# A two-layer graph network on one core: the first segment scan ahead of statistics, biases and weights; second rows asked for by SyncE; last destination rows stored in slot 0 and fetched ahead of look-ups

**Trace summary.** How to read it: one execution, slowest core, us unless ns; L and a number is a source line. 1 busy time by engine, 2 the same in 40 slices (tenths; PEclk the granted TensorE clock), 3 DMA queues, 4 the chain that set the end, 5 groups by cost and what they waited for, 6 DMA issues and landing times.

```text
span 2877.5 us, 54519 instructions
## 1 busy us (share of the span) xinstructions
PE 2833.2 (98%) x18457; PEld 2578.1 (90%) x18457; DVE 2303.8 (80%) x4051; ACT 1953.6 (68%) x2994; POOL 1735.2 (60%) x1437
## 2 busy tenths in 40 slices
PE   8999999999999999999999999999999999999996
PEld 7999999999999999999988888888888888888885
DVE  7787878777777777777768888888888888888885
ACT  6666666666666666666657777777777776666765
POOL 6666666666666666666555666666666663444444
PEclk9999999999999999999999999999999999999998
DMA  5555555555555555555445545544554558766773
GB/s 180 176 189 174 191 171 193 169 195 167 194 168 193 169 189 173 195 168 193 163 129 171 175 166 181 186 167 168 190 172 165 185 184 275 250 246 247 252 253 129
DMA packets 274267, 539.63 MB, mean 188 GB/s; under 512 B 39995, under 2 KB 167390, under 8 KB 274218
## 3 DMA queue, kind: packets, MB, share of 16 engines
q1 hardware_dynamic: 223898, 438.64, 45.6%
q0 software_dynamic: 50176, 99.91, 10.0%
q10 hardware_dynamic: 144, 0.52, 0.1%
HBM read 310.16 MB, written 231.91 MB: 188 GB/s over the span
## 4 chain that ended last, share of the span: by engine, by line
PE 97%; DVE 1%; POOL 1%; issue 0%; DMA 0%; ACT 0%; SPq 0%; POOLq 0%; DVEq 0%; ACTq 0%
PE pair L925 46%; PE pair L936 39%; PE pair L916 12%; POOL out_dram L474 0%; DVE y L634 0%; DMA xn<-in_x_dram 0%; ACT o L583 0%; DVE run L771 0%; DVE stats L640 0%; POOL slots L409 0%; DMA xe<-h_tab,h_row 0%; PE pair L1003 0%; POOL xe L421 0%; POOL xb L380 0%; DVE run L741 0%
## 5 line engine op out<-in xcount | busy, mean ns | idle before, releaser
L493 ACT ACTIVATE pair<-pair,bias 128x512 f32<-128x512 f32 x784 | 515.3, 664 | 641.5 <-PE pair L925 641.4
L627 DVE TENSOR_TENSOR h_lo<-pair,h_hi 128x1024 fp32r<-128x1024 f32 x392 | 478.7, 1221 | 318.1 <-ACT h_hi L495 317.1
L380 POOL TENSOR_TENSOR xb<-xn,b_row 128x1024 f32<-128x1024 f32 x196 | 469.7, 2397 | 321.0 <-DVE y L634 305.3
L936 PE MATMUL pair<-w_hi,h_hi 128*128 128x256 f32 x1960 | 557.0, 284 | 10.2 <-DVE run L741 6.6
L936 PE MATMUL pair<-w_lo,h_hi 128*128 128x256 f32 x1960 | 557.1, 284 | 0.0
L936 PE MATMUL pair<-w_hi,h_lo 128*128 128x256 f32 x1960 | 557.1, 284 | 0.0
L505 ACT ACTIVATE o<-y,nb,rs 128x256 f32<-128x256 f32 x784 | 407.5, 593 | 89.2 <-DVE nb L654 89.2
L397 POOL DMA_INDIRECT xe<-in_x_dram,idx x392 | 381.2, 973 | 138.2 <-issue 97.0
L634 DVE TENSOR_TENSOR y<-pair,xb 128x1024 f32<-128x1024 f32 x245 | 298.6, 1219 | 156.4 <-PE pair L936 156.4
L495 ACT CAST h_hi<-pair 128x1024 fp32r<-128x1024 f32 x392 | 397.2, 1013 | 12.3
L925 PE MATMUL pair<-xt_hi,w_hi 128*128 128x512 f32 x980 | 401.8, 410 | 0.9 <-DVE xt_lo L623 0.9
(11 more groups left out here) (121 smaller groups left out, 6353.6 us busy)
## 6 DMA issues: line engine op xcount, KB each, us to landing
out_dram<-o SPq DMA_DIRECT2D x196, 512.0 KB, 4.6
xn<-in_x_dram SPq DMA_DIRECT2D x195, 512.0 KB, 4.1
xdb_tab<-xdb SPq DMA_DIRECT2D x49, 512.0 KB, 6.7
h_tab<-src_h SPq DMA_DIRECT2D x49, 512.0 KB
h_tab<-dst_h SPq DMA_DIRECT2D x49, 512.0 KB, 5.0
run_tab<-run SPq DMA_DIRECT2D x49, 512.0 KB, 5.1
xn<-run_tab SPq DMA_DIRECT2D x49, 512.0 KB
xb<-xdb_tab SPq DMA_DIRECT2D x49, 512.0 KB, 4.0
```

The source lines that it names most:

```text
L380: nc.gpsimd.tensor_tensor(xb[:, b], xn[:, u], b3_row[:, :].unsqueeze(1).to_broadcast([P, S, D]), ALU.add).then_inc(xb_ok, 1)
L493: nc.scalar.activation(ps[:, k], ps[:, k], ACT.Relu, bias=bias[:, n, k:k + 1]).then_inc(hf_ok[n], 1)
L627: nc.vector.tensor_tensor(h_lo[:, h], ps[:, :, :], h_hi[:, h].bitcast(f32), ALU.subtract).then_inc(hlo_ok[n], 1)
L936: ins = nc.tensor.matmul(ps[:, s // 2, s % 2 * D:(s % 2 + 1) * D], a[:, k, s * P:(s + 1) * P], wx[:, w, k], start=first, stop=end)
```

**Timings so far.**

| | us |
|---|---|
| median of 3 runs | 2881.38 (2881.05 to 2882.0) |
| profiled execution | 2879.3 |
| its span | 2877.5 |
| TensorE matmul busy | 2833.2 (98%) |
| VectorE busy | 2303.8 (80%) |
| ScalarE busy | 1953.6 (68%) |
| GpSimd busy | 1735.2 (60%) |

**Computes.**

```python
def _sage_conv(x, src, dst, W_l, b_l, W_r):
    msgs = x[src]
    agg = segment_sum(msgs, dst, num_segments=N_NODES)
    deg = segment_sum(ones(E), dst, num_segments=N_NODES)
    mean = agg / maximum(deg, 1.0)[:, None]
    return mean @ W_l + b_l + x @ W_r

h = relu(_sage_conv(x, src, dst, W1_l, b1, W1_r))
h = relu(_sage_conv(h, src, dst, W2_l, b2, W2_r))
y = x + (h @ W3 + b3)
out = (y - mean(y)) / sqrt(var(y) + 1e-05)      # over the 256 features
```

**Change tried.** SyncE asks for the second 512 rows of `x`, in front of the biases, in place of ScalarE. In the first pass, slot 2, VectorE takes source rows and scan (`low_src`, `sum_up`) ahead of the low part of the rows to come, and the statistics of group 0 (`moments_rows`, which stood at the end of slot 1) come behind `low_h`; the small biases and the low parts of the last two weights move from the end of slot 1 to the end of slot 2. In `turn`, `store_dst(NE - 1)` moves from slot 1 to slot 0, GpSimd issues `fetch(0), look_up(1), fetch(1), look_up(2)` in place of `look_up(1), fetch(0), look_up(2), fetch(1)`, and `choose(1)` comes behind the residual and statistics of slot 1.

```diff
--- before.py
+++ after.py
@@ -212,6 +212,7 @@
         def _(sp):
             sp.dma_start(xn[:, 0], rows(x, 0)).then_inc(x_in[0], 16)
             sp.dma_start(w_raw[:, X1R], W1_r.rearrange("(k p) n -> p k n", p=P)).then_inc(w1_in, 16)
+            sp.dma_start(xn[:, 1], rows(x, 1)).then_inc(x_in[1], 16)
             for k in range(K):
                 sp.dma_start(bias[:, 0, k:k + 1], b1[k * P:(k + 1) * P].rearrange("(p a) -> p a", a=1)).then_inc(b1_in, 16)
             sp.wait_ge(cleared, 1)
@@ -317,7 +318,6 @@
                             load_seg(a + 1)
                         store_xdb(a)
                     if part == "turn" and u == 1:
-                        store_dst(NE - 1)
                         load_mask(0, 0)
                     if sums:
                         b = (u // 2 + 1) % 2
@@ -327,6 +327,8 @@
                             store_run(j, b)
                     if not (part == "first" and u < 2):
                         store(g - 2, u % 2)
+                    if part == "turn" and u == 0:
+                        store_dst(NE - 1)
                     if part == "last" and u == 0:
                         load_hd(0, 0)
                         load_hd(1, 1)
@@ -451,14 +453,12 @@
                     for s in range(S // 2, S):
                         note_slots(a * S + s)
                 if a == NE:
-                    pool.wait_ge(row_ok, 1)
-                    look_up(1)
                     pool.wait_ge(src_out, 16 * NE)
                     pool.wait_ge(dst_out, 16 * NE)
                     fetch(0)
-                    pool.wait_ge(row_ok, 2)
+                    look_up(1)
+                    fetch(1)
                     look_up(2)
-                    fetch(1)
                 if j >= 0 and j + 2 < NE:
                     fetch(j + 2)
 
@@ -479,7 +479,6 @@
 
         @block.scalar
         def _(act):
-            act.dma_start(xn[:, 1], rows(x, 1)).then_inc(x_in[1], 16)
             act.wait_ge(w1_in, 16)
             nc.scalar.copy(w_hi[:, X1R], w_raw[:, X1R]).then_inc(w_hi_ok, 1)
 
@@ -549,13 +548,15 @@
                         high_x(g + 2, u % 2, pair[u])
                     if layer1 and u % 2:
                         high_mean(a)
-                    if not (part == "first" and u < 2):
+                    if not (part == "first" and u < 3):
                         deviation(g - 2, u % 2)
                     if part == "last" and u == 3:
                         dst_high(0, 0)
                         mean_high(0, 0)
                     if not (part == "last" and u == 3) and not (part == "first" and u == 0):
                         high_h(g + 1, 0, (u + 1) % 2, pair[(u + 1) % 4])
+                    if part == "first" and u == 2:
+                        deviation(0, 0)
                     if not (part == "first" and u < 2):
                         normalise(g - 2, u % 2)
             passes(act, body)
@@ -803,16 +804,21 @@
                         low_h(g - 1, 1, 2, pair[(u + 3) % 4])
                     if layer1:
                         (low_dst if u % 2 else low_src)(a, pair[(u + 2) % 4])
+                    if part == "first" and u == 2:
+                        sum_up(0, pair[0])
                     if not (part == "last" and u >= 2) and not (part == "first" and u == 0):
                         low_x(g + 2, u % 2, pair[u])
                     if part == "first" and u == 1:
                         carries()
-                    if layer1 and u % 2 == 0:
+                    if layer1 and u % 2 == 0 and part != "first":
                         sum_up(a, pair[(u + 2) % 4])
-                    if not (part == "first" and u < 2):
+                    if not (part == "first" and u < 3):
                         factors_rows(g - 2, u % 2)
                     if not (part == "last" and u == 3) and not (part == "first" and u == 0):
                         low_h(g + 1, 0, (u + 1) % 2, pair[(u + 1) % 4])
+                    if part == "first" and u == 2:
+                        moments_rows(0, 0)
+                        factors_rows(0, 0)
                     if part == "first" and u == 1:
                         degrees()
                     if layer1:
@@ -827,8 +833,6 @@
                         dve.wait_ge(seg_out, 64)
                         nc.vector.memset(run[:, 1, :, G - 1:G], 0.0).then_inc(carry_ok, 1)
                         choose(0)
-                    if part == "turn" and u == 1:
-                        choose(1)
                     if sums and u % 2:
                         choose(j + 2)
                     if part == "turn" and u == 3:
@@ -841,8 +845,11 @@
                         mean_low(0, 0)
                     elif not (part == "first" and u == 0):
                         residual_rows(g - 1, (u + 1) % 2, pair[(u + 2) % 4])
-                        moments_rows(g - 1, (u + 1) % 2)
-                    if part == "first" and u == 1:
+                        if not (part == "first" and u == 1):
+                            moments_rows(g - 1, (u + 1) % 2)
+                    if part == "turn" and u == 1:
+                        choose(1)
+                    if part == "first" and u == 2:
                         small_biases()
                         low_w(X1L, 5)
             passes(dve, body)
```

**Predicted.** TensorE, busy 98% of the span, was taken to bound the kernel. Gains of 3.5 us (first scan), 4 us (turn) and 0.3 us (first rows) sum to 7.8 us, giving 2873.6 us, range 2869.5 to 2878.5.

**Outcome.** New time over old: 0.998, so close to no change.

The changed kernel takes 2874.57 us (median of 9 runs, 2871.21 to 2876.76) against 2881.05 us before (9 runs, 2879.6 to 2882.13): 6.5 us less, ratio 0.998 (95% interval 0.9972 to 0.9988). The profiled execution took 2872.57 us, its span is 2870.7 us, 6.8 us under the span before.

What follows compares the result with a forecast made beforehand.

Steps and rivals of the forecast that it cites:

- Removed wait in the turn: Turn: stored rows asked for 5.5 us earlier, fetch(0) ahead of four look-ups; block lands about 6 us earlier, 4.7 us wait goes.
- New wait behind the late look-up: Turn: look_up(1) after the fetch, slots near 1478 us, choose(1) holds up VectorE's scan and low part; new wait about 3 us.
- Clock in the turn: Turn: TensorE runs slowly after the 4.7 us wait for the first fetched block, so that wait costs about 7 us.
- First scan: First pass: 4.1 us of work and a 1.1 us low part move behind the scan; gain 3.5 us.
- The first step: First pass: the scan ends about 4.5 us earlier, after VectorE waits some 0.7 us for ScalarE's high part.
- the price of the moved work: Slot 3: next residual and low part delayed, waits of 1 to 2.5 us; three short waits about 5.5 us, clock not lowered.
- First rows: Start: rows asked for alone land about 1 us earlier, VectorE's chain behind the edge lists takes most back; gain 0.3 us.

**Why the sum came out right and its terms did not.**

**Main cause.** The gain is the turn's. With the turn's moves alone (last destination rows stored a slot earlier, first fetch ahead of the look-ups, `choose(1)` later), start and first pass left as they were, the kernel took 2874.82 us, against 2881.26 us before and 2874.57 us with the whole change. In the turn TensorE waited 4.7 us for the first fetched block and then ran at the lower of its two clock levels for a while (granted clock 0.50 from 1478 to 1482 us); the change cuts the wait to 1.75 us, and behind it the granted clock stays at 1.00. From the row stage ahead of the turn to the last one the trace shows 1386.6 us before and 1379.5 us after: 3.0 us of wait, 2.6 us of clock right behind it, and 1.5 us of a second slow stretch further on, whose cause stays open.

**Removed wait in the turn: right.** It was said that storing the last destination rows earlier and fetching ahead of four look-ups lands the block about 6 us earlier. The first fetch started at 1465.5 us in place of 1471.5 us. The whole gain needs both moves. With start and first pass changed in every case, the kernel took 2879.6 us with neither; with the early store alone it took 2876.15 us and TensorE still waited 3.6 us; with the new order alone GpSimd stood 6.51 us for the stored rows, TensorE waited 5.0 us and the kernel took 2878.74 us; with both it took 2874.57 us.

**New wait behind the late look-up: right in kind, too large.** With the look-up of block 1 behind the fetch, VectorE was held at `choose(1)` for 2.56 us, and TensorE behind it. TensorE's wait was put at about 3 us, with the slots landing near 1478 us; they landed at 1476.5 us, and the wait is 1.75 us.

**Clock in the turn: sized too small.** About 2.3 us were counted for the lower clock right behind the wait (7 us in all with the 4.7 us); it is 2.8 us. A second slow stretch was not counted: 19 us after the end of the wait, with no other wait between, 24 matmuls took 4.47 us in the kernel before and 2.99 us in the changed one. It does not follow from the wait alone: with the new order alone, behind a wait of 5.0 us, the same 24 took 2.99 us, and with the small biases moved ahead in the first pass, behind a wait of 1.73 us, they took 5.33 us. Together the turn gave 7.1 us by the trace where 4 us were forecast: 1.3 us because the new wait is shorter, 0.3 us by the clock behind it, 1.5 us by the second stretch.

**First scan: wrong, 3.5 us were forecast and no gain is shown.** VectorE's scan was to come ahead of statistics, biases and weights. Two kernels that differ in this reordering alone, both with the new turn and the old load, took 2874.82 us without it (2872.21 to 2877.16) and 2873.94 us with it (2872.24 to 2875.37), and reached the same row stage at 1454.60 and 1454.73 us. The first step held: the scan ended 4.1 us earlier and TensorE waited 2.1 us for it in place of 6.6 us. The step that failed is the price of the moved work, which was to come back as later waits of 1 to 2.5 us, none long enough to lower the clock. There was one such wait and it was 4.2 us, and the 48 matmuls behind it took 8.19 us in place of 5.75 us, with the granted clock at 0.50. So 6.6 us of wait and 2.5 us of slow matmuls became 2.1 and 4.2 us of wait and 2.4 us of slow matmuls. More than half of the 4.2 us is one instruction: the cast of the bias, 128 x 4 numbers, which took 0.15 us before and 2.32 us at its new place, where GpSimd adds rows (46.62 to 49.03 us) and the cast ends at 49.05 us. With the three small bias instructions moved ahead of the statistics, away from GpSimd's additions, the cast took 0.17 us, the wait 1.76 us, the 48 matmuls 5.98 us, and the kernel 2871.07 us. The Trainium skill, SBUF — State Buffer, "Who interferes with whom", says that casts and `tensor_scalar` can take the port pair that VectorE shares with GpSimd, and that one then blocks fully until the other's instruction ends. By that rule the trace agrees: the `tensor_scalar` on 128 x 256 numbers took 0.86 us beside GpSimd's addition and 0.28 us away from it. It ended 0.15 us after an addition of GpSimd in the changed kernel, and 0.16 us after one in the kernel before, where it took 0.88 us.

**First rows: 0.3 us forecast, not settled.** It was said that the first rows land about 1 us earlier when SyncE asks for the second ones; TensorE's first transposes began 1.3 us earlier (4.31 in place of 5.63 us). With the load by ScalarE again the kernel took 2873.94 us, and 2874.57 us with it by SyncE, which says nothing either way: the start varies by itself. The first 24 product matmuls took 5.72 us in the profiled execution of the kernel before, and 7.68 us in one that has the same code up to there. By their places in the traces the early load may be worth some 1.5 us: in two executions with ScalarE's load and slow first products, two transposes behind the first layer came at 26.03 and 26.18 us, with SyncE's load at 24.39 to 24.96 us. That VectorE takes most of it back does not show there. In four of the five executions with SyncE's load TensorE waited another 1.3 to 1.6 us, behind the first transposes, for the second rows.

The terms were 3.5, 4 and 0.3 us; the runs show none to speak of (0.9 us by the medians, within scatter), about 6.4 to 7.1 us, and an open rest near 1.5 us or less. The sum of 7.8 us came near the measured 6.5 us by luck: one term was too large by about what another was too small.

**What to carry to other kernels.**

When two waits are priced, price the clock with them: here a wait cut from 4.7 to 1.75 us brought 3 us of wait and 2.6 us of clock behind it, and one of 6.6 us that became two of 2.1 and 4.2 us brought no gain that could be measured. Work that is moved off a critical place comes back at the next one; add up the engine's whole line up to its next product, and look at what the neighbour engine runs beside the new place, since a cast of four columns (2.32 us) can stand behind an addition of a thousand. A transfer and the issue that depends on it must be moved together: of 5.0 us the store alone brought 3.4 us and the order alone no more than 0.9 us.

**What had not been expected of the hardware.**

- A cast of 128 x 4 numbers takes 0.15 to 0.17 us away from GpSimd's additions and 2.32 us beside one; it ends 0.02 us after the addition does (49.05 and 49.03 us).
- The clock can be low with no wait right ahead of it. In the turn, behind 24 matmuls of two columns each (2.57 to 2.95 us), the next 24 ran in 4.47 us in the kernel before, 4.45 us in the one with the first pass alone, 5.33 us in the one with the biases ahead, and 2.99 us in the other five. Why it fell in three kernels and not in five with the same work stays open. The windows (start:end, length, busy, granted clock, DMA share, GB/s) of the kernel before, and of the kernel with the biases ahead, show TensorE fully busy at 0.71 and 0.61:

```profile
1495.00:1500.00 5.00, 5.00 (x34) 0.71 0.03 5
```

```profile
1490.00:1495.00 5.00, 5.00 (x23) 0.61 0.10 31
```

- At the start the granted clock is given as 1.00 in every kernel while the first products run slowly, one matmul of 512 columns in 0.63 us in place of 0.39, in the changed kernel until 12.3 us. How long this lasts differs between executions of the same code: 24 matmuls in 5.72 or 7.68 us. The Trainium skill, TensorE: Matmul & The Clock Gate, "What's actually happening", says that the number of slow matmuls at a start varies from run to run with the gate's phase; that it varies the traces agree, while the phase is in none of them.
- Waits of 1.7 to 2.1 us left the granted clock at 1.00 right behind them in all runs here, one of 3.6 us lowered it for 12 transposes (2.82 us in place of 1.31), and waits of 4.2 us and more cost 1.7 to 2.8 us in slow matmuls.
